# Local attention: a string of order for each engine, and the rotation's sum on GpSimd

**Trace summary.** How to read it: one execution, slowest core, us unless ns; L and a number is a source line. 1 busy time by engine, 2 the same in 40 slices (tenths; PEclk the granted TensorE clock), 3 DMA queues, 4 the chain that set the end, 5 groups by cost and what they waited for, 6 DMA issues and landing times. The chain is left out here.

```text
span 1127.8 us, 21126 instructions
## 1 busy us (share of the span) xinstructions
PE 964.1 (85%) x7996; PEld 634.7 (56%) x7996; DVE 762.6 (68%) x1423; ACT 638.6 (57%) x979; POOL 355.0 (31%) x417
## 2 busy tenths in 40 slices
PE   5647888888879999999999986798887978989887
PEld 4312333333247777768989873366675635666655
DVE  3858888886033212384698896799885568998663
ACT  2403776777834433488786744775753366766531
POOL 0010233333300000002333365566760137568302
PEclk8855999999969999999999998999997999999979
DMA  4341111000500000000000200012112001121101
GB/s 150 105 119 29 30 31 30 2 2 2 152 25 1 1 1 1 1 1 1 1 1 2 99 1 1 10 39 51 31 39 81 1 1 28 25 57 30 30 1 38
DMA packets 29017, 35.32 MB, mean 31 GB/s; under 512 B 9839, under 2 KB 19183, under 8 KB 28655
## 3 DMA queue, kind: packets, MB, share of 16 engines
q1 hardware_dynamic: 26836, 29.78, 9.7%
q10 hardware_dynamic: 2080, 4.19, 1.2%
HBM read 21.58 MB, written 4.19 MB: 23 GB/s over the span
## 5 line engine op out<-in xcount | busy, mean ns | idle before, releaser
L660 ACT ACTIVATE hd_probs<-hd_ring 128x1024 f32<-128x1024 f32 (+1 forms) x192 | 148.2, 814 | 87.8 <-PE hd_ring L593 85.8
L1441 PEld LDWEIGHTS moe_ps<-all_arena,moe_hidden 128*128 128x128 f32 x1024 | 138.5, 191 | 50.4 <-issue 43.2
L1615 ACT ACTIVATE moe_hidden<-moe_ps,moe_b 128x512 f32<-128x512 f32 (+1 forms) x160 | 94.2, 602 | 91.4 <-PE moe_ps L1430 91.0
L1441 PE MATMUL moe_ps<-all_arena,moe_hidden 128*128 128x128 f32 x1024 | 140.2, 275 | 0.7 <-DVE all_x L1683 0.7
L1430 PE MATMUL moe_ps<-moe_xT,all_arena 128*128 128x512 f32 (+1 forms) x320 | 138.6, 516 | 0.0
L678 DVE TENSOR_REDUCE hd_block_max<-hd_ring 128x2 f32<-128x1024 f32 x96 | 115.9, 1220 | 15.5 <-PE hd_ring L572 8.4
L2105 POOL TENSOR_TENSOR la_turned<-la_qk,all_arena 128x512 f32<-128x512 f32 x64 | 102.9, 1630 | 66.5 <-PE la_A L2179 62.8
L1683 DVE SCALAR_TENSOR_TENSOR all_x<-moe_ps,moe_weight,all_x 128x128 f32<-128x128 f32 x128 | 36.7, 344 | 99.6 <-PE moe_ps L1441 94.0
L572 PE MATMUL hd_ring<-att_ka,att_qa 48*128 48x512 bf16 (+3 forms) x384 | 67.2, 364 | 33.5 <-PEq L57 17.8
L542 POOL TENSOR_SCALAR_AFFINE_SELECT hd_probs<-hd_probs 128x256 f32<-128x256 f32 x128 | 50.6, 405 | 135.9 <-ACT hd_probs L660 134.7
L610 PE MATMUL hd_ot<-hd_probs,hd_v_pad 128*32 128x512 f32 (+3 forms) x768 | 85.3, 521 | 4.0 <-POOL hd_probs L542 3.0
(11 more groups left out here) (343 smaller groups left out, 2154.6 us busy)
## 6 DMA issues: line engine op xcount, KB each, us to landing
la_v_before<-la_v SPq DMA_DIRECT2D x60, 130.0 KB, 2.3
att_parts<-prj_parts SPq DMA_DIRECT2D x24, 128.0 KB, 2.4
att_qa<-att_parts SPq DMA_DIRECT2D x96, 32.0 KB
all_arena<-L_ffn_W ACTq DMA_DIRECT2D x1, 2048.0 KB, 10.5
all_arena<-c_local_turn SPq DMA_DIRECT2D x2, 1024.0 KB, 6.6
att_ka<-att_parts SPq DMA_DIRECT2D x16, 96.0 KB
all_arena<-L_ffn_wqkv SPq DMA_DIRECT2D x6, 256.0 KB, 3.1
att_ka<-att_parts SPq DMA_DIRECT2D x16, 64.0 KB
```

The source lines that it names most:

```text
L660: act.activation(probs[:, n // 2 % A_PROBS, :, p, 0:w], ring[:, buf, :, 0:w], ACT.Exp).then_inc(free[buf], 1)
L1441: mm = pe.matmul(ps[:, EO + e % 2, tl * P:(tl + 1) * P], hidden[:, k % 4, tl * P:(tl + 1) * P], g.moe_w2[:, e, c, :], start=(c == 0 and tl ...
L1615: act.activation(hidden[:, k % 4, 0:width(grp)], ps[:, k % 4, 0:width(grp)], ACT.Gelu_apprx_tanh, bias=b1[:, e, c:c + 1]).then_inc(gelu_do ...
```

**Old kernel.**

- time, median of 3 runs: 1126.53 us (1125.59 to 1129.23)
- profiled execution, its own time: 1129.63 us
- its span: 1127.8 us
- busy over the span: TensorE, VectorE, ScalarE, GpSimd: 964.1, 762.6, 638.6, 355.0 us
- `sines`, L2105, x64: 102.9 us, mean 1630 ns
- `norms`, L2113, x32: 78.7 us, mean 2459 ns
- `cosines`, L2354, x32: 55.9 us, mean 1746 ns
- `rotate`, L2358, x32: 55.3 us, mean 1727 ns

**Reference program.**

```python
q, k, v = split(shift_token(x) @ wqkv)
q = l2norm(q) * q_scale
k = l2norm(k) * k_scale
q = q * cos * scale + rotate_half(q) * sin * scale
k = k * cos / scale + rotate_half(k) * sin / scale
o = softmax(q k^T over this window and the one before) @ v
x = x + o @ wo
```

**Change tried.** The loops over steps go. Each of four engines gets a string of letters, one for each piece of work; a letter's n-th appearance runs that piece on unit n. So the order on an engine no longer repeats from step to step. `rotate` moves from VectorE to GpSimd, with a new semaphore `cos_done` in place of VectorE's own wait after `cosines`. The instructions are otherwise the same. A letter `r` on ScalarE or `i` on VectorE does something only for the last unit of a group of roots.

```diff
+D_PE = ("qqqqqqqqvqvtqvstqvspqwptowvsrtoqvstrpqwpvowstorvqsrpqtpwtvowsorvsprtwtpovwsovsrptrwpvtowsorvsrtpvpwt"
+        "owsorsvprtwptowsorsrppwwoorr")
+D_ACT = ("scrcscscscssccscvrrsrcsvqkscvrrrqrkevspecpkqoscrrvkqocsevpreqkposcvkrqocevspecskqpqovkoverrpekqrpoqv"
+         "koepkeqvrpokqovvekepvqpqokoepeqvkpkoqoeeppoo")
+D_DVE = ("issscsscssisiicmlisicimilssocoasmlmilaciocsosimaclimailsococmlamlaoicocmlmailsaococmalmlaoicocmlmala"
+         "oomlmlooaaaa")
+D_POOL = ("kzssrrknnskskrnrsnrknssrnrksnrkknsksrrnnsskkrnrknsskrnrnsskrnrnkk")
+
+def in_order(letters, works):
+    seen = dict.fromkeys(works, 0)
+    for letter in letters:
+        work, u = works[letter], seen[letter]
+        seen[letter] += 1
+        work(u % BATCH, u // BATCH)
...
+                def rotate(b, c):
+                    pool.wait_ge(cos_done[b], c + 1)
+                    pool.wait_ge(sin_done[b], 2 * c + 2)
+                    pool.tensor_tensor(turned[b][:], turned[b][:], qk_tile(b, c), ALU.add).then_inc(rotated[b], 1)
...
-                for i in STEPS_TO_END:
-                    at(norms, i - 6)
-                    at(sines, i - 4)
-                    at(move_keys, i - 4)
-                    if i == 4:
-                        m.pool_zero(pool)
+                in_order(D_POOL, {"s": sines, "r": rotate, "n": norms, "k": move_keys, "z":
+                    zero_biases})
...
+                in_order(D_PE, {"q": project_qk, "v": project_v, "t": turn_qk, "s": scores, "p":
+                    turn_probs, "w": weigh, "o": turn_out, "r": project})
...
+                in_order(D_ACT, {"c": copy_qk, "s": square, "v": copy_v, "e": exponents, "q":
+                    copy_queries, "k": copy_keys, "o": copy_out, "p": copy_probs, "r": roots})
...
-                    step(dve.tensor_tensor(tile, tile, w.turn[:, c, 0, :, :].unsqueeze(2).broadcast_to([P, 2, D_HEADS, D_HEAD]), ALU.mult))
-
-                def rotate(b, c):
-                    dve.wait_ge(sin_done[b], 2 * c + 2)
-                    dve.tensor_tensor(turned[b][:], turned[b][:], qk_tile(b, c), ALU.add).then_inc(rotated[b], 1)
+                    dve.tensor_tensor(tile, tile, w.turn[:, c, 0, :, :].unsqueeze(2).broadcast_to([P, 2, D_HEADS, D_HEAD]),
+                                      ALU.mult).then_inc(cos_done[b], 1)
...
+                in_order(D_DVE, {"m": maxima, "l": less_maxima, "i": inverses, "o": outputs, "a":
+                    add_output, "s": sum_squares, "c": cosines})
```

More of the change, by code:

```diff
@@ L2028, in local_attention @@
         sin_done = each("sin_done")
+        cos_done = each("cos_done")
         rotated = each("rotated")
@@ L2049, in local_attention @@
         ZEROED = 4
[L2050 to L2055, removed]
         def root_group(u):
@@ L2123, in _, with zero_biases @@
                 pool.wait_ge(zeroed, ZEROED + 1)
-                for i in STEPS_TO_END:
-                    at(norms, i - 6)
-                    at(sines, i - 4)
-                    at(move_keys, i - 4)
-                    if i == 4:
-                        m.pool_zero(pool)
+                def zero_biases(b, c):
+                    m.pool_zero(pool)
+                in_order(D_POOL, {"s": sines, "r": rotate, "n": norms, "k": move_keys, "z":
+                    zero_biases})
             @block.tensor
```

**Predicted.** The prediction took TensorE and GpSimd to bound the changed local attention loop at 8.0 to 8.3 us a tile, not 8.82. About 0.55 us on some 14 steady tiles in two layers, 15 us, gave 1112 us, between 1094 and 1131.

**Effect.** Change in run time: -0.74%.

With the change the kernel takes 1120.05 us (1119.16 to 1120.58) against 1127.65 us before on the same chip (1125.59 to 1129.23), four executions each: a ratio of 0.9926, with a 95% interval of 0.9907 to 0.9946 (the two medians alone give 0.9933). That is 7.6 us less. The spans of the two profiled executions differ by more, 1117.4 against 1127.8 us, because the second one also came 4.5 us earlier to the first local attention (first copy into `hT` at 686.1, not 690.6 us), where nothing was changed.

The account below looks back on a forecast made before the run.

Parts of the forecast that it names:

- VectorE is relieved, and GpSimd and TensorE become the bound, at 8.0 to 8.3 us a unit: Steady local attention: VectorE falls from about 8.6 to about 6.5 us a tile; TensorE and GpSimd bound it at 8.0 to 8.3.
- The new order lets GpSimd's wait for the transposes go: GpSimd's loop in local attention: the strings put other tiles' work into the wait, 1.36 us in one turn, so it can go.
- The old loop costs 8.82 us a unit, so 0.55 us is gained on 28 units, 15 us: Local attention: six tiles from 760.71 to 813.65 us gave 8.82 each; about 0.55 saved on some 14 steady tiles, two layers.
- the forecast pace of 8.27: Steady local attention after the change: 8.82 less 0.55 us a tile, within the forecast bound of 8.0 to 8.3.
- The sum on GpSimd takes 1.9 us, as the norm product does: GpSimd's added third pass over 128x1024: estimated at 1.9 us, as the norm product took undisturbed at 764.59 us.
- One delay of 1.0 us a unit remains, from VectorE's one product of two SBUF operands: GpSimd's passes: one such VectorE product per tile, not two, so one 1.0 us delay is charged within 7.8 us a tile.
- The front of a layer gives little: Front of each stage: paced by ScalarE, so the change gives little there.
- the 1112 forecast: Whole kernel after the change: 1112 us, between 1094 and 1131; chances 0.70 faster, 0.10 within 0.3%, 0.20 slower.

**Why the prediction was right in its direction and its bound, and wrong in its size.**

**The main cause of the outcome.** Before, GpSimd stood idle in each unit until TensorE had transposed the tile whose buffer its next sine products write: 30.2 us of such waits between 714 and 826 us. The change puts the rotation's sum into that wait and takes it from VectorE, which was busy for 29.26 of 30 us. After it 7.5 us of those waits are left, GpSimd is busy for 19.71 of 20 us in the last third of the layer, and there its own passes set the pace: with the key half of the sum left out, a round of two units took 14.78 us and not 15.98, and the kernel, in a single execution, 1104.4 us, 15.6 less than the change (not all of it for the passes, as TensorE's clock also stayed at full speed through both loops of that run). So the gain is what lies between the old loop and a nearly full GpSimd: 8.31 to 8.11 us a unit over a whole layer, 3.0 us in each.

Neither part of the change brought it by itself. With the sum on GpSimd in the old loops the paces were 8.16 and 7.96 us a unit, so the move alone fills the wait; but the first norm product came 2.6 and 4.4 us later, and the kernel took 1127.55 us, level with before. What the new order adds is the start of each layer. With the new order but the sum on VectorE the kernel took 1156.03 us; that order was laid for the sum on GpSimd, so this does not show what an order made for VectorE could do. The move relieves VectorE and fills GpSimd's wait at once, and no run here tells the two apart.

**Point by point.**

- *VectorE is relieved, and GpSimd and TensorE become the bound, at 8.0 to 8.3 us a unit.* Right for VectorE, GpSimd and the pace: VectorE fell from 29.26 to 25.16 of 30 us, and the pace is 7.99 us in the last third and 8.11 in the mean. TensorE was not yet a bound: with half of the sum left out the round went at 7.39 us a unit.
- *The new order lets GpSimd's wait for the transposes go.* The wait went, but it took no new order: with the sum moved in the old loops 4.0 of the 30.2 us were left.
- *The old loop costs 8.82 us a unit, so 0.55 us is gained on 28 units, 15 us.* This is the step that failed. 8.82 us was read from six units between 760 and 814 us, a slow part of the layer. From the first norm product to the last the mean was 8.31 us, and the last third ran at 8.05 (the terms 3.51 + 0.40 + 2.88 + 1.36 of one turn add up to 8.15, but the turns start 8.05 us apart, as the records overlap a little). Against 8.31 the forecast pace of 8.27, which is 8.82 less 0.55, would have gained 1 us. The two measured paces differ by 0.2 us, which on 30 rounds makes 6 of the 7.6 us measured.
- *The sum on GpSimd takes 1.9 us, as the norm product does.* Too small: it takes 2.37 us undisturbed. The norm product has an operand that is one number per head, repeated over 64 elements; the sum has two full ones. A product of 128x1024 without such an operand took 2.35 us in the trace before (L2095, at 691.60 us), so the difference does not come from adding in place of multiplying. The Trainium skill (GPSIMD Engine Reference, Performance versus the Vector engine) gives about 2.6 cycles an element at 1.2 GHz for two inputs; for 1024 elements that makes an estimate of 2.2 us. The 2.37 us of the trace lie 0.15 us above it.
- *One delay of 1.0 us a unit remains, from VectorE's one product of two SBUF operands.* Right for the last third of the layer: in a round of two units there the four sine products took 5.95 us where they take 5.00 undisturbed, and one of the two sums 3.34 where it takes 2.37, so 0.96 us a unit. The Trainium skill (GPSIMD Engine Reference, Specifications) states such a contention: the engine shares its SBUF interfaces with VectorE, and contends with VectorE instructions that have two SBUF inputs.
- *The front of a layer gives little.* Right in the sum: counted from the copy into `hT`, the first norm product came 1.8 us sooner in the first layer and 0.8 us later in the second. But the front was where the new order paid: with the move alone it came 2.6 and 4.4 us later.
- *Not foreseen: TensorE's clock.* The cosine product, stretched to some 2.8 to 3.3 us by a GpSimd pass that began ahead of it, delays the maxima, and TensorE idles 2.1 to 2.7 us at three places of the order. In three of six cases its clock then fell to half, and eight transposes took up to 1.97 us, not 1.04. With TensorE repeating work in those gaps the kernel took 1115.40 us, 4.65 us less. In the layer where the clock then held, the stretch between the first and the last norm product fell from 123.6 to 121.0 us; in the other it fell elsewhere, and that stretch did not get shorter. So the lower clock cost some 2.6 us in one layer; where the rest of the 4.65 came from stays open.

The errors did not all pull the same way. The old pace was taken 0.51 us too slow, which is 14 us on 28 units; the new pace was put at 8.27 us and came out at 8.11, which gives 4.5 us back, although the clock fell. So it is in part luck that the time lies no further than 8 us from the 1112 forecast.

**What to carry to other kernels.**

Take the pace of a loop from its first round to its last and not from the stretch that shows the effect best: the forecast gain is a small difference of two paces, and 0.5 us of error in one of them doubled it. When work goes into another engine's wait, the gain ends where that engine is full, so add up its passes first, and take the price of each from a pass with the same kind of operands. Count the start of the loop as well: here the move alone lost at the start what it had gained in the loop. A new order also makes new idle times on engines that nobody meant to touch, and TensorE can pay for these twice, in the gap and in the clock behind it.

**What the runs showed of the hardware that was not expected.**

- Idle times of 2.11, 2.36 and 2.70 us on TensorE were followed by 1.2 GHz, idle times of 2.13, 2.32 and 2.67 us at the same places of the order in another layer were not. With the sum on GpSimd in the old loops it fell behind one of 2.04 us. So a gap of this size puts the clock at risk, and its length alone did not decide.
- On GpSimd a float32 sum of two full 128x1024 operands took 2.37 us, a product whose second operand is one number repeated over 64 elements 1.90 us.
- The contention goes both ways, and in these rows the pass that began second paid: a sum on GpSimd begun at 770.78 us took 2.38 us, and VectorE's cosine product begun 0.17 us behind it 3.29; a cosine product begun at 805.88 us took 1.32 us, and the sum begun 0.21 us behind it 3.34. In the run with the new order and the sum on VectorE an undisturbed cosine product took 1.22 us.
